# Mixer and routing on one core: the first pass over the tokens and the end of the routing rearranged

### What is the reference?

```python
h = layernorm(x) * (1 + ca) + sa
z, xBC, dt = split(h @ W_in)          # 512, 768, 8
dt = softplus(dt + dt_bias)
xs, B, C = split(silu(conv4(xBC) + conv_b))
state = state * exp(dt * A) + dt * xs * B      # token after token
y = state . C + D_skip * xs
y = rmsnorm(y * silu(z)) @ W_out + h
a, gate = split(y @ glu_w + glu_b)
x = x + ga * layernorm(y + a * sigmoid(gate))
h = layernorm(x) * (1 + cb) + sb
scores = sigmoid(h @ gate_w.T)        # 16 experts, 4 chosen by scores + gate_b
x = x + gb * (chosen experts, weighted, + shared expert)
```

### Which lines change?

In the first pass two of the four tiles of a group are normalized by ScalarE, from a shift that VectorE computes, and the low halves of the weights are split two groups later. The edges lie in DRAM by head and then by piece, without their rows of ones, which are set on chip; one transfer stores a piece, and for the second sequence two of the four go from ScalarE's queue. The mixer's first h, parameters and edges are loaded inside the first pass. The block at the end of the routing is joined with the mixer's: expert loads start in its last half, choice, places and row copies of the last steps take other positions, and the indirect stores are divided among the last halves. VectorE clears the padding on chip, only its two id columns are loaded, and its 16 transfers go out two at a time with the last expert loads among them.

```diff
+        def store_piece(eng, b, p, done):
+            ends = cs_dram[b].rearrange("s c h p i -> (s c h) p i")[:, p, :]
+            eng.wait_ge(piece_done, PIECES * b + p + 1)
+            eng.dma_start(ends.rearrange("(g r) i -> r g i", r=P), sums[b][:, p, :, :].bitcast(F32)).then_inc(done, 16)
...
-                def store_pieces(b, queue_pieces):
-                    ends = cs_dram[b].rearrange("s c p h i -> (s c) p h i")
-                    for p in queue_pieces:
-                        sp.wait_ge(piece_done, PIECES * b + p + 1)
-                        for g in range(ALL // P):
-                            sp.dma_start(ends[g * P // H:(g + 1) * P // H, p, 0:H, :],
-                                         sums[b][:, p, g, :].bitcast(F32)).then_inc(c_in, 16)
...
+                def first_loads():
+                    sp.wait_ge(stored[0], 16)
+                    sp.dma_start(h_first[0][:, :, :], h_dram[0][0, 0]).then_inc(h_first_in[0], 16)
+                    sp.wait_ge(stored[MSTEPS % HBUF], 16 * (MSTEPS // HBUF + 1))
+                    sp.dma_start(h_first[1][:, :, :], h_dram[0][1, 0]).then_inc(h_first_in[1], 16)
+                    sp.wait_ge(first_out, 16 * (1 + PIECES))
+                    sp.dma_start(par_first[:, :, :, :].rearrange("p n c h -> p (n c h)"),
+                                 par_dram[:, 0, 0].rearrange("p n c h -> p (n c h)")).then_inc(par_first_in, 16)
+                    sp.wait_ge(heads_set, 1)
+                    for c in range(CH):
+                        ends = cs_dram[0, 0, c]
+                        sp.dma_start(ends_j[c][0:PIECES * H, :].bitcast(F32), ends.rearrange("h p i -> (h p) i")
+                                     ).then_inc(ends_first_in[c], 16)
+                        sp.dma_start(ends_i[c][PIECES * H:EROWS, :, :].bitcast(F32), ends.rearrange("h p i -> p h i")
+                                     ).then_inc(ends_first_in[c], 16)
...
-                        sp.wait_ge(rounded, 3)
-                        for m in range(NB * STEPS * CH * PIECES // P):
-                            sp.dma_start(every[m * P:(m + 1) * P, :], ones_out[:, :].bitcast(F32)).then_inc(c_in, 16)
-                store_pieces(0, range(PIECES))
-                store_pars(0)
-                store_pieces(1, range(PIECES))
-                store_pars(1)
-                sp.wait_ge(c_in, CONSTS + 16 * (1 + NB * STEPS * CH * PIECES // P + NB * (1 + PIECES * ALL // P)))
+                for p in range(PIECES):
+                    store_piece(sp, 0, p, first_out)
+                store_pars(0, first_out)
+                first_loads()
+                for p in range(2):
+                    store_piece(sp, 1, p, c_in)
+                store_pars(1, c_in)
+                sp.wait_ge(c_in, CONSTS + 16 * (1 + 1 + PIECES))
...
+                    pe.wait_ge(xn2_done, n + 1)
...
+                def normalize(n):
+                    act.wait_ge(shift_done, n + 1)
+                    for c in range(BY_DVE, MT):
+                        last = act.activation(x[n % XBUF][:, c, :], x[n % XBUF][:, c, :], ACT.Identity,
+                                              bias=shift[n % 2][:, c - BY_DVE:c - BY_DVE + 1], scale=rs[n % 2][:, c:c + 1])
+                    last.then_inc(xn2_done, 1)
...
+                normalize(0)
                 act.wait_ge(mod_done, 1)
                 for n in range(GROUPS):
+                    if n + 1 < GROUPS:
+                        normalize(n + 1)
                     modulate(n)
...
+                for p in range(2, PIECES):
+                    store_piece(act, 1, p, c_in)
...
+                    dve.scalar_tensor_tensor(shift[n % 2][:, :], mv[n % 2][:, BY_DVE:MT, 0], -1.0, rs[n % 2][:, BY_DVE:MT],
+                                             ALU.mult, ALU.mult).then_inc(shift_done, 1)
+                    for c in range(BY_DVE):
...
-                        weights_lo(n - 4)
+                    if n == 4:
+                        scale_weights()
+                    if 6 <= n < 6 + len(pieces):
+                        weights_lo(n - 6)
...
+            if g >= STEPS - 1:
+                pe.wait_ge(tanh_done[0], STEPS + 1)
+            else:
+                pe.wait_ge(rows_done[1], g)
+                pe.wait_ge(st_done[1], up_to(CH * (g + 2), CH * (STEPS + 1)))
+            POS = place_bank(g)
...
+                     picked=(i - 1, 1 - p) if last else None)
-            half(None, None, (1, n), routed=(0, n, 0), chosen=(n - 1, 1), early=(1, n - 2, 0))
+            half(None, None, (1, n), routed=(0, n, 0), located=(n - 1, 1))
...
-                    ends = cs_dram[b, bass.ds(i - 1, 1), c].rearrange("o p h i -> (o p) h i")
-                    sp.dma_start(ends_j[c][:, :].bitcast(F32), ends.rearrange("p h i -> (p h) i")
+                    ends = cs_dram[b, bass.ds(i - 1, 1), c].rearrange("o h p i -> (o h) p i")
+                    sp.dma_start(ends_j[c][0:PIECES * H, :].bitcast(F32), ends.rearrange("h p i -> (h p) i")
                                  ).then_inc(ends_in[c][b], 16)
-                    sp.dma_start(ends_i[c][H:EROWS:H + 1, :, :].bitcast(F32), ends[:, 0:H, :]
+                    sp.dma_start(ends_i[c][PIECES * H:EROWS, :, :].bitcast(F32), ends.rearrange("h p i -> p h i")
...
+                def load_raw(r):
+                    if r >= 2:
+                        sp.wait_ge(raw_in[r % 2], 16 * (r // 2))
+                    if r >= RAW:
+                        sp.wait_ge(lo_done, r - RAW + 1)
+                    sp.dma_start(raw[r % RAW], t["experts"][r]).then_inc(raw_in[r % 2], 16)
+
+                for r in range(EARLY):
+                    load_raw(r)
+                sp.wait_ge(y2T_ps[1], N + 1)
+                for tile, name in ((first, "block_first"), (pad0, "pad0")):
+                    sp.dma_start(tile[:, :], t[name]).then_inc(consts, 16)
+                sp.dma_start(pad_ids[:, :, :], t["pads"][0:NE * P, D:RW].rearrange("(e p) r -> p e r", p=P)
+                             ).then_inc(consts, 16)
+                for r in range(EARLY, 7):
+                    load_raw(r)
+                store(1, N)
+                for r in range(7, 9):
+                    load_raw(r)
+                sp.wait_ge(h2_done[1], N + 1)
+                sp.dma_start(h2_dram[1, N - 1:N].rearrange("o p c d -> p (o c) d"), h2[1][0][:, :, :]
+                             ).then_inc(h2_stored[1], 16)
+                for r in range(9, RAW):
+                    load_raw(r)
+                sp.wait_ge(pads_set, 1)
+                sp.wait_ge(pad_done, 1)
+                _, pad_rows = nc.values_load_multi_w_load_instructions(
+                    pad_at[0:1, :], [mybir.EngineType.SP],
+                    min_val=0, max_val=NE * CAP - P, skip_runtime_bounds_check_because=REASON)
+                for e in range(NE):
+                    if e >= 2:
+                        sp.wait_ge(padding[e % 2], 16 * (e // 2))
+                    sp.dma_start(xs_dram[bass.ds(pad_rows[e], P), :], pads[:, e, :]).then_inc(padding[e % 2], 16)
+                    if e % 3 == 2 and RAW + e // 3 <= NE:
+                        load_raw(RAW + e // 3)
+                load_raw(NE)
...
+                def high(r):
+                    act.wait_ge(raw_in[r % 2], 16 * (r // 2 + 1))
+                    act.activation(wh[:, r, :] if r < NE else sh[:, :], raw[r % RAW], ACT.Copy).then_inc(hi_done, 1)
+
+                for r in range(0, 3):
+                    high(r)
+                normalize(act, 1, N, 0)
+                modulate(act, 1, N, 0)
+                score_tanh(act, 1, N, 0)
+                copy_rows(act, 1, N - 1, 1)
+                for r in range(3, 6):
+                    high(r)
+                copy_rows(act, 0, N, 0)
+                high(6)
+                copy_rows(act, 1, N, 0)
+                for r in range(7, NE + 1):
...
-                assign(dve, N - 1, 1)
+                dve.wait_ge(y2T_ps[1], N + 1)
+                then_wait(dve.memset(pads[:, :, :], 0.0))
+                dve.wait_ge(consts, 16 * 3)
+                dve.tensor_copy(pads[:, :, D:RW], pad_ids[:, :, :]).then_inc(pads_set, 1)
                 choose(dve, N, 0)
-                for r in range(0, 3):
-                    low(r)
                 read_positions(dve, N, 0)
                 assign(dve, N, 0)
                 stand_alone(dve, run_done)
-                dve.wait_ge(consts, 32)
...
-                for r in range(3, 8):
+                for r in range(8):
...
+                def half(first, second, tail, soon=None, routed=None, chosen=None, placed=None, copied=None, sent=None, late=None, picked=None, located=None):
+                    if tail:
+                        decay_state(*tail, 1)
+                    if routed:
+                        root_norm3(pool, *routed)
+                    if located:
+                        scatter(pool, 0, STEPS - 2, 0, slice(2, 6))
+                    if sent:
+                        scatter(pool, *sent, slice(0, 2))
```

(130 more changed lines are left out.)

212 lines of the change are left out of this document (52 added, 160 removed).

### Where does the old version spend its time?

The page is one execution under the profiler, slowest core; times in us unless marked ns, Lnnn a source line. Parts: engine busy times, 40 slices in busy tenths (PEclk is TensorE's granted clock), DMA queues, the critical chain, the costliest instruction groups (busy, mean ns, idle before and its releaser), DMA issues. The chain is left out here.

```text
span 1828.9 us, 35852 instructions
## 1 busy us (share of the span) xinstructions
PE 1590.6 (87%) x10690; PEld 1338.0 (73%) x10690; DVE 1335.8 (73%) x3318; ACT 1115.0 (61%) x2278; POOL 987.7 (54%) x940
## 2 busy tenths in 40 slices
PE   6656999999999999999999999841799999996898
PEld 4225787777777778778777777731799999995665
DVE  6764788888888888888888888735455555553698
ACT  2324766677676776767767677524577777774321
POOL 1102333556656565565655656557366666665554
PEclk9777999999999999999999999965899999998999
DMA  8521011112222122121221212129666666663998
GB/s 285 182 86 56 23 44 34 56 64 75 70 63 73 61 81 67 63 73 61 78 70 63 73 61 75 53 93 302 195 212 201 215 212 201 214 201 104 399 399 318
DMA packets 147896, 240.24 MB, mean 131 GB/s; under 512 B 25644, under 2 KB 94508, under 8 KB 147536
## 3 DMA queue, kind: packets, MB, share of 16 engines
q1 hardware_dynamic: 122368, 168.45, 28.8%
q0 software_dynamic: 25344, 69.50, 10.4%
HBM read 130.51 MB, written 109.48 MB: 131 GB/s over the span
## 5 line engine op out<-in xcount | busy, mean ns | idle before, releaser
L2082 POOL DMA_INDIRECT ys_dram<-byo,bids x272 | 260.8, 959 | 141.6 <-ACT byo L2011 98.7
L1433 DVE SCALAR_TENSOR_TENSOR cv<-xc,convw,cv 128x256 f32<-128x256 f32 x576 | 300.0, 588 | 17.6 <-ACT cv L1293 17.4
L990 POOL DMA_INDIRECT xs_dram<-rows,dest x256 | 263.1, 1028 | 76.5 <-issue 68.9
L2044 DVE TENSOR_TENSOR bff<-bgs,bank 128x256 f32<-128x256 f32 x136 | 57.2, 421 | 148.4 <-ACT bgs L1994 148.4
L115 PE MATMUL bank<-wh,bhh 128*128 x544 | 154.3, 284 | 0.1
L117 PE MATMUL bank<-wh,bhl 128*128 x544 | 154.0, 283 | 0.0
L116 PE MATMUL bank<-wl,bhh 128*128 x544 | 153.7, 283 | 0.0
L1332 ACT ACTIVATE xdt<-yy 128x512 f32<-128x512 f32 x64 | 40.3, 629 | 158.9 <-POOL yy L1634 158.9
L115 PE MATMUL bank<-hTh,win_hi 128*128 128x256 f32 x384 | 115.7, 301 | 17.4 <-POOL hTl L1621 14.0
L1634 POOL TENSOR_TENSOR yy<-yy,zs 128x512 f32<-128x512 f32 x64 | 87.5, 1366 | 70.9 <-DVE yy L1474 70.4
L2011 ACT ACTIVATE byo<-bank,bws 128x256 f32<-128x256 f32 x272 | 114.1, 471 | 17.2 <-PE bank L117 1.4
(11 more groups left out here) (268 smaller groups left out, 5282.5 us busy)
## 6 DMA issues: line engine op xcount, KB each, us to landing
bx<-xs_dram SPq DMA_DIRECT2D x272, 129.0 KB
cy<-ys_dram SPq DMA_DIRECT2D x32, 1024.0 KB, 12.8
px<-in_x SPq DMA_DIRECT2D x16, 512.0 KB, 5.0
h_t<-phT SPq DMA_DIRECT2D x16, 512.0 KB, 4.4
hT<-h_t SPq DMA_DIRECT2D x32, 256.0 KB
xr<-in_x SPq DMA_DIRECT2D x32, 256.0 KB
x_dram<-xr SPq DMA_DIRECT2D x32, 256.0 KB, 2.0
h_dram<-h SPq DMA_DIRECT2D x32, 256.0 KB, 2.6
```

The source lines that it names most:

```text
L990: pool.indirect_dma_start(out=xs_dram[:, :], out_offset=bass.IndirectOffsetOnAxis(ap=dest[p][:, CH * b + c, k:k + 1], axis=0), in_=rows[b] ...
L1433: dve.scalar_tensor_tensor(cv[b][:, m, :], xc[b][:, m, tap:tap + GROUP], convw[:, m, tap:tap + 1], cv[b][:, m, :], ALU.mult, ALU.add).then ...
L2082: pool.indirect_dma_start(out=ys_dram[:, :], out_offset=bass.IndirectOffsetOnAxis(ap=ids[u % XBUF][:, n:n + 1], axis=0), in_=yo[u % YBUF][ ...
```

### What were the times without the change?

| | before |
|---|---|
| time, median of 3 | 1835.46 us (1832.92 to 1839.27) |
| profiled execution | 1830.96 us, span 1828.9 us |
| PE busy | 1590.6 us (87%) |
| DVE busy | 1335.8 us (73%) |
| ACT busy | 1115.0 us (61%) |
| POOL busy | 987.7 us (54%) |
| DMA | 240.24 MB, mean 131 GB/s |

### Faster or slower?

Change in run time: -1.9%.

The changed kernel takes 1802.51 us (median of 8, 1799.79 to 1803.93) against 1836.39 us for the kernel before, measured beside it (median of 8): 33.9 us less, a ratio of 0.9811 with a 95% interval of 0.9799 to 0.9824. Every run of it is faster than every run of before.

What follows compares the result with a forecast made beforehand. The prediction took the long middle as TensorE-bound and the routing's end as GpSimd-bound, with gains at the mixer's two ends: 13 + 6 + 12 = 31 us of 1835.5, hence 1804 us, range 1788 to 1819.

Steps and rivals of the forecast that it cites:

- The order of the first pass: First pass, 36 to 83 us: later low-half splits remove 13.3 us of VectorE waits, ScalarE normalizing about 4; 13 us kept.
- That discount: First pass: only 13 of 17 us kept, for TensorE's reduced clock and ScalarE's queue depending on the next group.
- The end of the first pass: From the edge stores to the mixer's first loads and ScalarE's split: stores 3 us, loads already made another 3; 6 us.
- The wider stores on two queues: End of the first pass: four wider stores replace eight edge stores that take SyncE 5.52 us; worth 3 us.
- The loads made ahead: End of the first pass: the mixer's first loads, going out at 143.12 us before, are already made; worth 3 us.
- The end of the routing: GpSimd-bound routing's end: joining blocks removes most of a 9.25 us gap, fewer late scatters free the last decay; 12 us.
- contention among transfers: Routing's end: padding two at a time among the loads may ease contention or finish last; counted within the 12 us.
- The strongest way to slower: Mixer: 64 pairs of edge loads in 512-byte pieces, each 0.7 us late, lose 45 us: 1849 us; unlikely, slower 0.03 overall.

### Why was the prediction right on the whole, and where it wasn't?

The main cause is the first pass. In it VectorE waited 13.3 us, four times, for high halves of the weights that ScalarE could make only behind the group in hand. With nothing but the low halves moved two groups later the kernel took 1818.56 us against 1833.04 us, 14.5 of the 33.9 us that the whole change brings; with half of the normalizing moved to ScalarE as well it took 1815.10 us, 17.9 us less. The joined block at the end of the routing is a second, smaller cause: with the boundary between the mixer's block and the routing's put back into the changed kernel it took 1805.58 us, against 1801.24 us on the same chip for the changed kernel with only the limit on its padding transfers lifted. The other parts, among them the edge stores, the first loads and the new positions in the last steps, were tried in no run by themselves; what is said of them is read from the traces.

The prediction was 13 us from the order of the first pass, 6 us from its end and 12 us from the end of the routing: 31 us in sum, 1804 us. The measured 1802.51 us is close to it, but its terms are not: one was too small and two too large. That the sum came so close is luck in part, as these errors cancel.

- **The order of the first pass, 13 us.** The mechanism was right, the term too small: at TensorE's matmuls for the second sequence's sums, near the end of the first pass, it measured 20.4 us in one profile and 19.2 us in another. The prediction had counted 17 us (13.3 of waits and some 4 of normalizing) and struck off 4 for TensorE's reduced clock and ScalarE's queue. That discount is the step that failed. The low halves alone brought the step sizes forward by 16.8 us (the four waits, a further wait of 2.1 us behind them, and 0.9 us ahead), the normalizing by 4.1 more. The clock was no fixed obstacle: between 40 and 60 us it was granted at 0.67 while TensorE waited for VectorE, and at 0.90 once work came with fewer gaps.
- **The end of the first pass, 6 us.** It measured 3.7 us, from those sums to the mixer's first matmul. The wider stores on two queues gave all of it: the parameters leave 0.4 us after the last operation on them has started, not 4.0 us. The loads made ahead, counted at 3 us, gave nothing: from the parameters' store to the mixer's first matmul it takes 9.3 us, against 9.1 before. ScalarE's split does come 2.1 us sooner behind that store, but TensorE's first matmul needs the low half from GpSimd as well, and GpSimd starts at 122.34 us, 3.0 us after ScalarE. Before, that start lay hidden behind the load of h. The trace shows GpSimd's queue raising the mixer's 38 semaphores from 119.2 to 122.1 us; no run raised them elsewhere.
- **A spread that the prediction didn't reckon with: the clock at the mixer's start.** From 20 to 40 us behind the mixer's first matmul the clock stood at 1.00 in the kernel before, and at 0.84 to 0.85 in the first profile of the changed kernel and in both kernels that change only the first pass. It isn't shown to be a price of the change: in the second profile of the changed kernel it stood at 1.00. The mixer took 1041.7 us up to GpSimd's first indirect store behind the last step in the first profile and 1039.0 us in the second, so up to 2.7 us of the gain come and go from profile to profile. Ahead of the last steps, at GpSimd's 57th decay of the state, the two profiles stand at 934.6 and 932.0 us behind the mixer's first matmul, against 932.4 us before; at that indirect store they stand 0.5 us behind and 2.2 us ahead of the kernel before, so the last steps, where choice and stores were moved, bring some 1.7 us in both. The Trainium skill, in "TensorE: Matmul & The Clock Gate", Part 1, says that TensorE's clock is gated by how busy it has been recently; the trace agrees in direction, with 0.67 and 0.90 at 13.03 and 16.91 us of work in 20 us of the first pass. Why the mixer's start gets 0.85 in some profiles and 1.00 in others at the same 18 us of work stays open.
- **The end of the routing, 12 us.** From the first indirect store behind the last step to the first load of the expert blocks it measured 8.4 us in one profile and 5.9 us in another, or 10 and 8 us with the 1.7 us of the last steps. Joining the blocks did end GpSimd's wait of 9.25 us at the meeting of all engines between them, and putting that boundary back cost 4.8 to 7.3 us of the stage in the traces; the time grew by 3 to 4 us, or 7 us by the ratios. Against the gain stand two stretches in which GpSimd, whose indirect stores bound this stage, gets nothing done. One is a wait of 5.47 us at 1196 us: ScalarE holds back the next rows until earlier indirect stores have landed. The expert loads make up more than half of it (2.22 us with 13 of the 17 loads cut down, against 5.25 us). The other is one long store, 5.59 to 7.44 us in the changed kernel and 2.99 us before. Its length goes with the number of low-half splits (the subtractions that make the low halves of the expert weights) that VectorE runs beside it without a gap: 3 splits and 2.99 us, 4 and 3.85, 6 and 5.59, 7 and 7.44, 9 and 8.20. No run moved the splits, and six others without a gap let the stores through in 1.20 to 1.43 us, so the cause is in part argued. The prediction looked for contention among transfers; sending the padding two at a time or all at once made no difference (1801.24 us).
- **The strongest way to slower, edge loads too late for the exponents, 1849 us.** It didn't come: the matmuls that read the edges wait for no transfer, and the mixer takes 1041.7 us against 1041.2 us.

### What carries over to other kernels?

Where two engines hand work back and forth in one order, look for the operation that waits for the other engine's result of the same round, and put it one or two rounds later: the waits that it ends were worth their whole sum here, as the other engines had room. Don't discount such a gain for a clock that is low because its engine was waiting. Before a load is made early, ask what else the first consumer waits for: here an engine that started later took all that the early loads gave. And profile a kernel twice before a difference of 2 or 3 us in one stage is put down to a change.

### What did the runs show of the hardware?

A GpSimd indirect store that takes 0.96 us by itself can stretch to several times that beside VectorE's subtractions of two tiles in SBUF. In the changed kernel a store issued at 1229.65 us lasts 5.59 us, to 0.84 us after the last of six such subtractions (splits) that run back to back up to 1234.40 us. In all eight profiles one store ends 0.84 us after the last split of such a run, with 2.99 or 3.00, 3.85, 5.59, 7.44 and 8.20 us beside 3, 4, 6, 7 and 9 splits. But six splits just as dense, from 1208.91 us on, stretch the stores beside them only to 1.20 to 1.43 us. The long ones all stand beside splits that directly follow two conversions on VectorE; why is open.

The Trainium skill, in "SBUF — State Buffer", section "SBUF: two separate sides", says that VectorE and GpSimd share one pair of ports under an exclusive lock: a VectorE operation with two inputs in SBUF and a GpSimd operation that reads SBUF block each other, and whichever starts first has the pair for the whole instruction. The traces agree in part. The splits have two inputs in SBUF, and stores beside them are stretched; but a lock for one instruction wouldn't hold a store over six or nine splits, of 0.94 us each, as the long stores show. A gap between splits, or splits placed behind the last indirect store, wasn't tried.
